# Decoder layer, one core: the dense weights of the first stage accumulated chunk by chunk from column chunks of w2, and products of the identity ahead of the first transposes

## The edit

w2 is loaded in four column chunks instead of four row tiles, alternating with the row chunks of w1, and x tiles 2 and 3 are loaded ahead of the mask. `w2_transpose(c)` now gives the whole of chunk c of the contraction. `attn_chunk(c)` adds that chunk to all four blocks of `attn`, which stand in four PSUM banks (2 to 5); the last chunk is added block by block (`attn_last`), between transposes of x. `warm` makes 5 and 7 products of the identity with itself, before the first and the second transpose of w2. The masked weights are written over the mask in SBUF instead of in PSUM, and the low parts of blocks 0 and 2 are made on GpSimd instead of VectorE; the low part of w1 chunk 2 moves likewise. Seven transposes of x stand ahead of `dense(0)`; the context's transposes and group 0's key and value projections move behind it. The order of group 0's work on all engines is changed to suit, in the manner of the lines shown, and of a few statistics in the last layer norm.

```diff
@@ -187,8 +187,9 @@
 
         F_BANKS = (1, 3, 3, 2, 2, 1, 1)
         LORA_BANKS, ROUTE_BANK = (4, 3), 5
-        X_AT = (1, 3, 4, 5, 6, 7, 9, 11)
-        X1_AT = (8, 10, 12, 13, 14, 15, 16, 17)
+        TR_BANKS, W2_BANKS, AT_BANK = (6, 7, 0, 1, 6, 7, 0, 1, 6, 7, 6, 7, 6, 7, 6, 7, 6, 7), (0, 1, 6, 7), 2
+        X_AT = (0, 1, 2, 3, 4, 5, 6, 9)
+        X1_AT = (10, 11, 12, 13, 14, 15, 16, 17)
         LAST = HKV - 1
 
 
@@ -198,13 +199,12 @@
                 sp.dma_start(dst, src).then_inc(sm[name], 16)
 
             for c in range(C):
-                sp.dma_start(WQr[:, c, :], rows(w2)[:, c, :]).then_inc(w2_in[c], 16)
-            for c in range(C):
+                sp.dma_start(WQr[:, :, c * P:(c + 1) * P], rows(w2)[:, :, c * P:(c + 1) * P]).then_inc(w2_in[c], 16)
                 sp.dma_start(WOr[:, c, :], rows(w1)[:, c, :]).then_inc(w1_in[c], 16)
             for i in range(2):
                 sp.dma_start(X[:, i, :], x_v[:, i, :]).then_inc(x_in[i], 16)
+            sp.dma_start(X[:, 2:4, :], x_v[:, 2:4, :]).then_inc(x_in[2], 16)
             load(SMASK, rows(smask), "mask_in")
-            sp.dma_start(X[:, 2:4, :], x_v[:, 2:4, :]).then_inc(x_in[2], 16)
             load(CTX[:, :, :], ctx_v, "ctx_in_")
             load(QS[0:1, 0, 0, :], b2.rearrange("(a n) -> a n", a=1), "b2_in")
             for i in (2, 3):
...
@@ -261,13 +261,19 @@
                     m = pe.transpose(o[:, out_at:out_at + P], src, ID[:, :])
                 m.then_inc(sm["tr_mm"], 1)
 
-            def w2_transpose(t):
-                if t == 0:
+            def w2_transpose(c):
+                if c == 0:
                     pe.wait_ge(sm["ident"], 2)
-                pe.wait_ge(w2_in[t], 16)
-                for c in range(C):
-                    m = pe.transpose(bank[:, t, c * P:(c + 1) * P], WQr[:, t, c * P:(c + 1) * P], ID[:, :])
+                pe.wait_ge(w2_in[c], 16)
+                for t in range(C):
+                    m = pe.transpose(bank[:, W2_BANKS[c], t * P:(t + 1) * P], WQr[:, t, c * P:(c + 1) * P], ID[:, :])
                 m.then_inc(sm["w2t_mm"], 1)
+
+            def warm(n):
+
+                pe.wait_ge(sm["ident"], 2)
+                for _ in range(n):
+                    pe.matmul(bank[:, AT_BANK, 0:P], ID[:, :], ID[:, :], start=True, stop=True)
 
             def x_tile(t, n):
                 pe.wait_ge(x_in[t if t < 2 else 1 + t // 2], 16)
...
-            def attn_weights(s):
+            def attn_part(c, s):
+                return mm3(bank[:, AT_BANK + s, :], WOh[:, c, s * P:(s + 1) * P], WOl[:, c, s * P:(s + 1) * P],
+                           WQh[:, c, :], WQl[:, c, :], start=c == 0, stop=c == C - 1)
+
+            def attn_chunk(c):
+
+                pe.wait_ge(sm["w2t_lo"], c + 1)
+                if c == 0:
+                    pe.wait_ge(sm["w1_lo_first"], 1)
+                else:
+                    pe.wait_ge(sm["w1_lo_rest"], c)
+                for s in range(C):
+                    attn_part(c, s)
+
+            def attn_last(s):
                 if s == 0:
                     pe.wait_ge(sm["w2t_lo"], C)
-                for c in range(C):
-                    if s == 0:
-                        pe.wait_ge(sm[("w1_lo_even", "w1_lo_odd")[c % 2]], c // 2 + 1)
-                    m = mm3(bank[:, (4, 5, 0, 1)[s], :], WOh[:, c, s * P:(s + 1) * P], WOl[:, c, s * P:(s + 1) * P],
-                            WQh[:, c, :], WQl[:, c, :], start=c == 0, stop=c == C - 1)
-                m.then_inc(sm["at_mm"], 1)
+                    pe.wait_ge(sm["w1_lo_rest"], C - 1)
+                attn_part(C - 1, s).then_inc(sm["at_mm"], 1)
...
 
+            warm(5)
             w2_transpose(0)
+            warm(7)
             w2_transpose(1)
+            attn_chunk(0)
             w2_transpose(2)
+            attn_chunk(1)
             w2_transpose(3)
-            attn_weights(0)
-            ctx_tile(0, 0)
-            attn_weights(1)
-            x_tile(0, 1)
+            pe.wait_ge(sm["w2t_lo"], 3)
+            x_tile(0, 0)
+            attn_chunk(2)
+            attn_last(0)
+            attn_last(1)
+            pe.wait_ge(sm["w2t_lo"], 4)
+            x_tile(1, 1)
             pe.wait_ge(sm["w2t_lo"], 1)
-            attn_weights(2)
+            x_tile(2, 2)
+            attn_last(2)
+            attn_last(3)
+            pe.wait_ge(sm["w2t_lo"], 2)
+            x_tile(3, 3)
             pe.wait_ge(sm["tr_lo"], 1)
-            ctx_tile(1, 2)
-            pe.wait_ge(sm["w2t_lo"], 2)
-            attn_weights(3)
+            x_tile(4, 4)
             pe.wait_ge(sm["tr_lo"], 2)
-            x_tile(1, 3)
+            x_tile(5, 5)
             pe.wait_ge(sm["tr_lo"], 3)
-            x_tile(2, 4)
-            pe.wait_ge(sm["at_lo"], 2)
-            values(0)
+            x_tile(6, 6)
+            pe.wait_ge(sm["at_masked"], 1)
+            dense(0)
+            pe.wait_ge(sm["at_masked"], 2)
+            dense(1)
             pe.wait_ge(sm["tr_lo"], 4)
-            x_tile(3, 5)
-            pe.wait_ge(sm["w2t_lo"], 3)
-            dense(0)
-            pe.wait_ge(sm["w2t_lo"], 4)
-            dense(1)
+            ctx_tile(0, 7)
             pe.wait_ge(sm["tr_lo"], 5)
-            x_tile(4, 6)
+            ctx_tile(1, 8)
             pe.wait_ge(sm["x_added"], 1)
             dense(2)
-            pe.wait_ge(sm["tr_lo"], 6)
-            x_tile(5, 7)
             pe.wait_ge(sm["x_added"], 2)
             dense(3)
+            pe.wait_ge(sm["tr_lo"], 6)
+            x_tile(7, 9)
             pe.wait_ge(sm["x_added"], 3)
             dense(4)
...
-            def w2_hi(t):
-                act.wait_ge(sm["w2t_mm"], t + 1)
-                copy(WQh[:, :, t * P:(t + 1) * P], bank[:, t, :].rearrange("p (c n) -> p c n", n=P)).then_inc(sm["w2t_hi"], 1)
+            def w2_hi(c):
+                act.wait_ge(sm["w2t_mm"], c + 1)
+                copy(WQh[:, c, :], bank[:, W2_BANKS[c], :]).then_inc(sm["w2t_hi"], 1)
...
             def at_hi(s):
                 act.wait_ge(sm["at_masked"], s + 1)
-                copy(VWh[:, 0, s, :], bank[:, (4, 5, 0, 1)[s], :]).then_inc(sm["at_hi"], 1)
+                copy(VWh[:, 0, s, :], SMASK[:, s, :]).then_inc(sm["at_hi"], 1)
...
+            w1_hi(0)
             w2_hi(0)
             w2_hi(1)
-            w2_hi(2)
-            w1_hi(0)
-            w2_hi(3)
             w1_hi(1)
             w1_hi(2)
+            w2_hi(2)
             w1_hi(3)
+            w2_hi(3)
+            x_hi(0, 0)
             b2_hi()
-            ctx_hi(0, 0)
             at_hi(0)
+            x_hi(1, 1)
+            x_hi(2, 2)
+            at_hi(1)
+            at_hi(2)
+            x_hi(3, 3)
             wkv_hi(0)
-            x_hi(0, 1)
-            at_hi(1)
-            ctx_hi(1, 2)
-            at_hi(2)
+            at_hi(3)
+            x_hi(4, 4)
+            x_hi(5, 5)
+            x_hi(6, 6)
+            gelu(0)
             wq_hi(0, 0)
-            x_hi(1, 3)
-            at_hi(3)
-            x_hi(2, 4)
             wq_hi(0, 1)
+            wq_hi(0, 2)
+            wq_hi(0, 3)
+            gelu(1)
+            ctx_hi(0, 7)
             wo_hi(0, 0)
-            x_hi(3, 5)
-            v_hi(0)
-            wq_hi(0, 2)
+            ctx_hi(1, 8)
...
-            def w2_lo(t):
-                dve.wait_ge(sm["w2t_hi"], t + 1)
-                w = slice(t * P, (t + 1) * P)
-                lo_part(WQl[:, :, w], bank[:, t, :].rearrange("p (c n) -> p c n", n=P), WQh[:, :, w])\
-                    .then_inc(sm["w2t_lo"], 1)
+            def w2_lo(c):
+                dve.wait_ge(sm["w2t_hi"], c + 1)
+                lo_part(WQl[:, c, :], bank[:, W2_BANKS[c], :], WQh[:, c, :]).then_inc(sm["w2t_lo"], 1)
...
                 dve.wait_ge(sm["at_mm"], s + 1)
-                a = bank[:, (4, 5, 0, 1)[s], :]
-                dve.tensor_tensor(a, a, SMASK[:, s, :], ALU.mult).then_inc(sm["at_masked"], 1)
+                dve.tensor_tensor(SMASK[:, s, :], bank[:, AT_BANK + s, :], SMASK[:, s, :], ALU.mult)\
+                    .then_inc(sm["at_masked"], 1)
 
             def at_lo(s):
                 dve.wait_ge(sm["at_hi"], s + 1)
-                lo_part(VWl[:, 0, s, :], bank[:, (4, 5, 0, 1)[s], :], VWh[:, 0, s, :]).then_inc(sm["at_lo"], 1)
+                lo_part(VWl[:, 0, s, :], SMASK[:, s, :], VWh[:, 0, s, :]).then_inc(sm["at_lo_odd"], 1)
...
+            w1_lo(0)
             w2_lo(0)
             w2_lo(1)
             w2_lo(2)
-            w1_lo(0)
             w2_lo(3)
-            w1_lo(2)
+            x_lo(0, 0)
+            masked(0)
             b2_lo()
-            masked(0)
-            ctx_lo(0, 0)
-            at_lo(0)
             masked(1)
-            x_lo(0, 1)
+            x_lo(1, 1)
+            masked(2)
+            x_lo(2, 2)
             at_lo(1)
-            masked(2)
-            ctx_lo(1, 2)
-            at_lo(2)
             masked(3)
-            x_lo(1, 3)
+            x_lo(3, 3)
             at_lo(3)
-            x_lo(2, 4)
-            x_lo(3, 5)
-            v_lo(0)
```

(254 more changed lines are left out.)

2 lines of the change are left out of this document (removed).

## What the kernel has to compute

```python
attn = jnp.einsum('ds,td->st', w1, w2) * sparse_mask          # 512 x 512 dense weights, masked
x = layernorm(x + gelu(einsum('bds,st->bdt', x, attn) + b2))  # einsum over s
x = layernorm(x + cross_attention(x, ctx, wq, wk, wv, wo))    # 32 query heads, 8 kv heads, rope, softmax
x = layernorm(x + x @ W.T + b + routed_lora(x))               # LoRA of 8 experts, mixed by a router
```

## Baseline

| what | before |
|---|---|
| time, median of three runs | 517.17 us |
| profiled execution: time | 517.51 us |
| profiled execution: span | 515.7 us |
| mean granted TensorE clock over the span | 0.986 |
| TensorE busy | 494.3 us (96%) |
| VectorE busy | 410.7 us (80%) |
| GpSimd busy | 268.3 us (52%) |
| ScalarE busy | 259.1 us (50%) |
| chain that ended last: share of TensorE | 88% |

### Its profile

The page is one execution under the profiler, slowest core; times in us unless marked ns, Lnnn a source line. Parts: engine busy times, 40 slices in busy tenths (PEclk is TensorE's granted clock), DMA queues, the critical chain, the costliest instruction groups (busy, mean ns, idle before and its releaser), DMA issues.

```text
span 515.7 us, 7983 instructions
## 1 busy us (share of the span) xinstructions
PE 494.3 (96%) x2629; PEld 420.7 (82%) x2629; DVE 410.7 (80%) x742; ACT 259.1 (50%) x462; POOL 268.3 (52%) x345
## 2 busy tenths in 40 slices
PE   4899999999999999999999999999999999989992
PEld 3688888888888888888888888888888888868781
DVE  3458989887788788878887888788878869999475
ACT  4372466653555356535742673467255634363332
POOL 3264355853584367426742775276537632127624
PEclk9899999999999999999999999999999999989997
DMA  8934010221023002400230024002200330000004
GB/s 294 354 90 162 2 42 0 83 94 29 2 81 122 0 0 81 122 0 0 81 122 0 0 81 122 0 0 81 81 0 0 103 42 2 0 1 1 1 1 162
DMA packets 27596, 31.48 MB, mean 61 GB/s; under 512 B 6321, under 2 KB 14769, under 8 KB 27578
## 3 DMA queue, kind: packets, MB, share of 16 engines
q1 hardware_dynamic: 27578, 31.25, 19.2%
HBM read 29.15 MB, written 2.10 MB: 61 GB/s over the span
## 4 chain that ended last, share of the span: by engine, by line
PE 88%; DVE 3%; POOL 2%; ACT 2%; DMA 2%; issue 1%; SPq 1%; POOLq 0%; ACTq 0%; DVEq 0%
PE bank L255 24%; PE bank L257 24%; PE bank L256 24%; PE bank L347 11%; PE bank L354 3%; DMA CTX<-in_ctx_dram 2%; PE bank L261 2%; PE bank L387 1%; DVE VWl L1102 1%; POOL NW L1680 1%; POOL RS L1682 0%; POOL NW L1678 0%; POOL NW L1676 0%; ACT WQh L762 0%; DVE BST L1152 0%
## 5 line engine op out<-in xcount | busy, mean ns | idle before, releaser
L1691 POOL TENSOR_TENSOR QS<-QS,SIN 128x512 f32<-128x512 f32 x64 | 82.8, 1294 | 130.2 <-ACT QS L762 126.8
L1102 DVE TENSOR_TENSOR VWl<-bank,VWh 64x512 fp32r<-64x512 f32 (+1 forms) x132 | 90.9, 688 | 21.1 <-ACT VWh L762 19.4
L255 PE MATMUL bank<-XTh,WQh 128*128 128x512 f32 x256 | 102.3, 400 | 0.0
L762 ACT ACTIVATE VWh<-bank 64x512 fp32r<-64x512 f32 (+1 forms) x132 | 78.0, 591 | 44.3 <-PE bank L257 43.0
L257 PE MATMUL bank<-XTh,WQl 128*128 128x512 f32 x256 | 99.9, 390 | 0.0
L256 PE MATMUL bank<-XTl,WQh 128*128 128x512 f32 x256 | 99.7, 390 | 0.0
L762 ACT ACTIVATE QS<-bank 128x512 f32<-128x512 f32 x64 | 38.3, 598 | 112.8 <-PE bank L257 112.8
L347 PEld LDWEIGHTS bank<-KBD,QR 128*128 128x128 f32 x512 | 61.8, 191 | 2.3
L347 PE MATMUL bank<-KBD,QR 128*128 128x128 f32 x512 | 62.3, 275 | 0.0
L1216 DVE TENSOR_TENSOR bank<-bank,COS 128x512 f32<-128x512 f32 x64 | 44.6, 697 | 20.2 <-ACT QS L762 19.8
L1667 POOL TENSOR_TENSOR WOl<-WOr,WOh 128x512 fp32r<-128x512 f32 x32 | 41.2, 1289 | 31.9 <-ACT WOh L762 31.9
(11 more groups left out here) (146 smaller groups left out, 949.3 us busy)
## 6 DMA issues: line engine op xcount, KB each, us to landing
WQr<-in_L_xattn_wq_dram SPq DMA_DIRECT2D x8, 1024.0 KB, 5.5
WOr<-in_L_xattn_wo_dram SPq DMA_DIRECT2D x8, 1024.0 KB, 5.4
KVr<-in_L_xattn_wk_dram SPq DMA_DIRECT2D x8, 256.0 KB, 3.8
KVr<-in_L_xattn_wv_dram SPq DMA_DIRECT2D x8, 256.0 KB, 4.1
out_dram<-X SPq DMA_DIRECT2D x8, 256.0 KB, 2.1
X<-in_x_dram SPq DMA_DIRECT2D x3, 512.0 KB, 10.3
WQr<-in_L_attn_w_dram SPq DMA_DIRECT2D x4, 256.0 KB, 4.0
WOr<-in_L_attn_w_dram SPq DMA_DIRECT2D x4, 256.0 KB, 5.7
```

The source lines that it names most:

```text
L255: pe.matmul(o, lh, rh, start=start, stop=False)
L762: return act.activation(o, i, ACT.Copy)
L1102: return dve.tensor_tensor(o, i, f32(hi), ALU.subtract)
L1691: pool.tensor_tensor(q, q, SIN[:, :].unsqueeze(1).broadcast_to([P, 2, S]), ALU.mult)\
```

## On the chip

Run time went down by 1.2%.

The changed kernel takes 510.41 us, the median of four runs from 509.86 to 510.70, against 517.12 us (514.99 to 517.27, four runs) before on the same chip: a ratio of 0.9877, with a 95% interval of 0.9853 to 0.9900. That is 6.7 us less; by the interval, 5.2 to 7.6 us.

A forecast was written before the change was run, and what follows sets the result against it. The prediction took TensorE to bound the kernel from the first dense tile on. 5.0 us of waits and most of 1.6 us of clock, less about 0.5 us given back, made a gain near 6 us: 511.2 us, range 508.0 to 514.2.

The forecast's parts named there:

- The waits: TensorE's four waits in the first 31 us: the first, 3.53 us, stays; the other three go, saving 5.0 us.
- the wait for the second piece of w2: TensorE's wait of 1.30 us near the start, for the tile of w2 after the first, said to go.
- The clock: TensorE's granted clock averaged 0.84 between 10 and 20 us, about 1.6 us of work lost; most would be regained.
- The identity products: Products of the identity on TensorE fill the first waits, those for w2, and cost nothing.
- What is given back: ScalarE's key and value weight split stands ahead of the last weight block's split; TensorE waits about 0.5 us there.
- The way to the other side: In group 0 TensorE might wait for keys and rotations, lowering its clock: 7 to 8 us lost, 518.5 us.

## Review

### Why the prediction was right

The prediction was a gain of 6 us from the first 31 us, 511.2 us; the kernel took 510.41 us instead of 517.12, a gain of 6.7 us. The main cause of the outcome is that behind the first two pieces of w2 TensorE no longer waits ahead of the first dense tile, neither for all of w2 to be split nor for the context, and so keeps its full clock: the first weight product starts at 7.08 us instead of 10.50 and the first dense tile at 22.13 us instead of 30.73 (some projections that stood ahead of it now stand behind). Putting back the accumulation block by block alone raised the ratio to the kernel before from 0.988 to 0.996, and putting back a wait for the context alone raised it to 0.997; each takes most of the gain. They don't add up, since each also loses the clock. The moves of the mask's product into SBUF and of low parts to GpSimd were not tried alone.

**The waits, forecast at 5.0 us.** Right in kind, too large in size. The kernel before idled 8.56 us in its four waits (3.53, 1.30, 1.76, 1.97), and the last three were said to go. The changed one idles 1.52 us at the start and spends 4.34 us on identity products (2.29 and 2.05), as it must wait for the first two chunks of w2 in any case. So 2.7 us of waiting are saved. The step that failed is the wait for the second piece of w2: it did not go but grew from 1.30 to 2.05 us, since without the products, too, that chunk's transpose started only at 6.40 us. The waits for w2 also differ from run to run: in a run with the loads of the kernel before and only later work moved, the first weight product started at 9.32 us instead of 10.50, and the wait for the context took part of that up again, so that its transpose started at 16.16 us instead of 16.84.

**The clock, forecast at 1.6 us.** Under-sized: it was the larger term. It was taken from a granted clock of 0.84 over 10 us, but the instructions' spacing shows more. In the kernel before products stand 0.43 us apart at first and 0.23 later:

```profile
11.09 0.63 PE L256 MATMUL bank<-WQl,WOh 128*128 128x512 f32 x1
11.52 0.63 PE L257 MATMUL bank<-WQh,WOl 128*128 128x512 f32 x1
...
13.78 0.40 PE L257 MATMUL bank<-WQh,WOl 128*128 128x512 f32 x1
14.01 0.40 PE L255 MATMUL bank<-WQh,WOh 128*128 128x512 f32 x1
```

Six products of the first weight block and six of the second are so spaced (2.4 us lost), the 16 transposes of w2 took 3.91 us where 16 of x take 1.97 at the full clock (1.9 us), and the context's first four took 0.77 us from start to start instead of 0.36 (0.4 us): 4.7 us. After the change only the first four transposes are slow, 0.86 us (0.5 us). That leaves 4.2 us for the clock.

With 2.7 us of waits and 0.6 us given back (below) the sum is 6.3 us, against 6.82 us measured at the third group of attention scores of the first key/value group (86.02 us instead of 92.84), ahead of which both kernels have done the same work. Of the rest 0.4 us is a gap ahead of the third dense tile of the kernel before, too short to be listed as a wait. The two terms were off in opposite directions, by 2.3 and 2.6 us. That the sum held is luck.

At the slow clock this trace agrees with the Trainium skill, "TensorE: Matmul & The Clock Gate", section "Wait — 56ns, not 53.3ns?", which gives 426.7 ns from start to start for 512 columns at 1.2 GHz and 215.7 ns at 2.4 GHz: here it is 0.43 us. At the full clock the 0.23 us measured here are a little more than it states.

**The identity products, said to cost nothing.** Nearly right: they hold up the second transpose of w2 by at most 0.3 us (6.72 us instead of 6.40), and without them the changed kernel loses 1.74 us at the third group of scores, as its first nine weight products run 0.43 us apart. In the kernel before, with its old order of loads and work, such products brought nothing (ratio 1.002): the context's wait only grew, from 1.97 to 3.06 us.

**What is given back, forecast at 0.5 us.** The size was right (0.61 us) by luck, the reason was not. It was said that ScalarE's split of the key and value weights would hold up the last weight block. That cost 0.2 us: the block's masked product was done at 22.86 us and its copy started at 23.06. What held TensorE was VectorE's subtraction behind it, 1.50 us instead of the 0.68 of the same subtraction on another block.

**The way to the other side, new stalls in the first key/value group.** It didn't come: TensorE has no idle time listed there. But such a loss is possible. With the loads of the kernel before and another new order of the same work (ScalarE's splits of the key, value and query weights behind those of x), the kernel was slower (ratio 1.007), and VectorE stood out with two normalizations of 3.05 us instead of 1.00.

**What the prediction passed over.** It took it as given that time saved at the start reaches the end. In the old order most of it doesn't: with the context's load moved ahead alone, the last weight product started at 22.26 us instead of 27.85 (part of that because w2 landed sooner in that run), the first dense tile only 2.0 us earlier, and the ratio was 0.998, since ScalarE's queue stood until 21.67 us at a load for the next stage, ahead of the splits of x. The chain that ended last in the kernel before says the same; pieces of it, with start and length:

```profile
6.71 10.08 DMA CTX<-in_ctx_dram
...
28.33 0.63 ACT WQh L762
...
34.84 1.28 ACT L797
36.13 0.59 ACT bank L797
36.74 0.70 DVE X L1193
37.49 0.50 PE bank L300
```

It runs through the context's load, so that a faster start alone brings nothing, and from 28.33 to 36.72 us through ScalarE: splits, of the next stage's query and output weights among them, then the load of GELU's table, GELU itself and VectorE's residual sum, for which the third dense tile at 37.49 us waits. That TensorE hardly idles from the first dense tile on did not mean that it set the pace there. The changed order puts the splits of x first. Which of the later moves are needed for that stays open: a version with ScalarE's splits moved and the context early gained 2.85 us at the third dense tile and lost all but 0.44 us of it before the scores. It also passed over the reordered statistics of the last layer norm; from the traces they bring 0.7 us, which was not tried alone. Those 0.7 us are not in the 6.82, so the 7.6 us between the profiled executions hold them as well.

### What to carry to other kernels

Where a first stage waits for loads, let each piece that lands go all the way: here a chunk of the contraction that could be multiplied when it was split was worth more than the wait it saved, since TensorE kept its clock. Before moving work to an earlier time, follow every in-order queue behind it to the next instruction that waits for a load; a wait that goes on one engine is of little use while another engine's queue stands. And read what a slow clock costs from the spacing of the instructions, at either speed, not from the mean granted clock of a stretch.

### What the runs showed of the hardware that was not expected

The clock column can hide a cold start. In the kernel before the windows view gives, with the stretch and its length, the engines' busy times, the granted clock, DMA share and GB/s:

```profile
0.00:10.00 10.00, 3.91 (x16) 3.12 (x16) 3.33 (x6) 4.55 (x8) 2.26 (x9) 1.00 0.80 264
```

The clock is given as 1.00, while each of the 16 transposes took 0.24 us, twice the 0.12 us of those at the full clock (16 in 1.97 us, in the changed kernel).

VectorE's time changed with where its operands lay and what GpSimd did. The changed kernel masks the weights into SBUF; its timeline of VectorE for two subtractions of the same form:

```profile
21.58 0.68 DVE L1123 TENSOR_TENSOR VWl<-QR,VWh 128x512 fp32r<-128x512 f32 x1
...
23.71 1.50 DVE L1123 TENSOR_TENSOR VWl<-QR,VWh 128x512 fp32r<-128x512 f32 x1 [0.25 <-ACT VWh L783]
25.14 1.27 DVE L1123 TENSOR_TENSOR XTl<-bank,XTh 128x512 fp32r<-128x512 f32 x2
```

and of GpSimd:

```profile
21.80 1.62 POOL L1736 TENSOR_TENSOR VWl<-QR,VWh 128x512 fp32r<-128x512 f32 x1 [1.33 <-ACT VWh L783]
23.39 2.98 POOL L1678 TENSOR_TENSOR KVl<-KVr,KVh 128x512 fp32r<-128x512 f32 x2
```

The subtraction that started while GpSimd was at work took 1.50 us, the one that started just before GpSimd 0.68, and GpSimd's own then took 1.62 instead of about 1.30. The two that followed, which read one operand from PSUM, took 0.63 us each beside the same GpSimd work. That agrees with the Trainium skill, "GPSIMD Engine Reference", section "1. Specifications", which says that GpSimd shares its SBUF interfaces with VectorE and contends with instructions that have two SBUF inputs. It was seen in the traces, not tested by a run of its own.
